# Attention loop of a graph network on one Trainium2 core: ScalarE's evictions moved to the head of each step, the value multiply behind the transposes, and a lag of four steps instead of three

## The chip, the cores and the metric

The kernel runs on one core of one Trainium2 chip. The metric is the device time of one execution, in microseconds (us). Before the change the median of three runs is 636.21 us (635.42 to 637.33).

## The reference

The input is 512 nodes with 512 channels and 16384 edges. One transformer layer with sparse attention (8 heads of 64 channels) and a feed-forward part comes first, then a two-layer relational graph network, with layer norms around them. The part that the change touches is the attention over edges:

```
q = (z @ Wq + bq).reshape(L, H, D); k, v likewise
scores = einsum('ehd,ehd->eh', q[row], k[col]) * scale + bias
p = exp(scores - segment_max(scores, row)[row])
alpha = p / segment_sum(p, row)[row]
out = segment_sum(alpha[:, :, None] * v[col], row)
x = x + out.reshape(L, C) @ Wo + bo
```

## The kernel before, in words

The kernel turns the sparse attention into a dense one. An earlier stage adds up, in the large tile `dense` (view `mats`), a 512 by 512 matrix of edge weights for each head. Attention then works on whole rows of nodes: a **step** is one pair of heads (of 4 pairs) and one block of 128 rows (of 4 blocks), so there are `STEPS` = 16 steps, numbered 0 to 15. Steps 0 to 3 belong to pair 0, steps 4 to 7 to pair 1, and so on. All engines run their own program in their own order, and semaphores tie them together.

For step j the work goes through these hands:

- TensorE, `scores(j)` (L1049, L1053): the scores of two heads into two of the banks 0 to 3 (two steps fit), and a bf16 matmul that pushes pairs without an edge away. It waits until the exponentials of step j-2 have read the banks (`exp_done`).
- VectorE, `largest(j)` (L824): the extreme of each row of both heads.
- ScalarE, `exponentials(j)` (L567, two instructions): into the tile `exps` (part of `pool_mem`), which holds four steps. From step 4 on it also waits until TensorE has turned step j-4 (`prob_mm`).
- VectorE, `weigh` (L830): times the edge weights, with the row sums; `invert` (L836); then `scale` (L841) normalizes the odd head, and ScalarE's `scaled(j)` (L573) the even one.
- TensorE, `turn_probs(j)` (L1072): four transposes for each head into banks 4 and 5. There is one bank for each head, so each half waits until ScalarE has emptied the same half of step j-1 (`prob_ev`).
- ScalarE, `probs_turned(j)` (L583, two instructions): empties the two banks into the SBUF tile of turned rows (`ring` for pairs 0 and 2, `pool_mem` for 1 and 3).
- TensorE, `values(pair)` (L1084), once in four steps: turned rows times v. It waits for all eight evictions of its pair. ScalarE's `heads_out` (L589) empties the result, and `heads_product(pair)` (L1093, whose matmuls are recorded at L928) multiplies it by Wo.

Each of TensorE's and ScalarE's programs is one loop over i, written by hand. In iteration i the scores and exponentials are those of step i, and turning and eviction are those of step j = i - `LAG`. ScalarE's `scaled` and VectorE's `weigh`, `invert` and `scale` are two, one and two steps behind. At i = 16 TensorE waits for all exponentials (banks 0 to 3 are reused by `heads_product`), and from there the pipeline drains: the last turns and values stand between the products with Wo. After that come the layer norm, the feed-forward part and the graph network, which the change leaves alone. SyncE starts the loads of later weights when `inverted` or `value_mm` reach certain counts: W1 after `values(2)`, whose tile `ring` it reuses.

Of the kernel before, what the change touches and what calls it, by code (L numbers as in the profile page):

```python
# [68 lines left out]
TINY = 1e-37  # L69
PAIRS = H // 2  # L70
STEPS = PAIRS * NC
LAG = 3
TILE0, EV0 = RING, 2

COLS = ["L0_gnn_ln1_g", "L0_gnn_ln1_b", "L0_gnn_bq", "L0_gnn_bk", "L0_gnn_ln2_g", "L0_gnn_ln2_b", "L0_gnn_b1"]
# [8 lines left out]
def build(nc, x, src, dst, etype, attr, cols, rows, wq, wk, wv, wo, w1, w2, basis, att, gates, roots, out):  # L84
# [4 lines left out]
    with ctx:  # L89
# [187 lines left out]
        def exps_of(j, e):  # L277

            return exps[:, (2 * j + e) % H, :]

        def probs_of(h):

            return (even_probs, odd_probs)[h // 2 % 2][:, h % 2]
# [178 lines left out]
        def _(act):  # L462
# [92 lines left out]
            def counts_turned(t, c):  # L555

                act.wait_ge(counts_mm, NC * t + c + 1)
                act.activation(counts_t[t][:, c, :], ps[:, 4 + c, :], ACT.Copy).then_inc(counts_ev, 1)

            def exponentials(j):  # L560

                act.wait_ge(max_ready, j + 1)
                if j >= H // 2:

                    act.wait_ge(prob_mm, 2 * (j - H // 2 + 1))
                for e in range(2):
                    act.activation(exps_of(j, e), ps[:, 2 * (j % 2) + e, :], ACT.Exp, scale=-1.0,  # L567
                                   bias=neg_max[:, j, e:e + 1]).then_inc(exp_done, 1)

            def scaled(j):  # L570

                act.wait_ge(inverted, j + 1)
                act.activation(exps_of(j, 0), exps_of(j, 0), ACT.Copy, scale=inverse[:, j, 0:1]).then_inc(normed[0], 1)  # L573

            def probs_turned(j):

                pair, r = divmod(j, NC)
                if pair >= 2 and r == 0:

                    act.wait_ge(value_mm, pair - 1)  # L580
                for e in range(2):
                    act.wait_ge(prob_mm, 2 * j + e + 1)
                    act.activation(probs_of(2 * pair + e)[:, :, r * P:(r + 1) * P],  # L583
                                   ps[:, 4 + e, :].rearrange("p (c n) -> p c n", c=NC), ACT.Copy).then_inc(prob_ev, 1)

            def heads_out(pair):

                act.wait_ge(value_mm, pair + 1)
                act.activation(heads_t[:, pair, :], ps[:, 6 + pair % 2, :], ACT.Copy).then_inc(head_done, 1)  # L589

            act.activation(gate[:, 0, 0:1], colv[:, 0:1], ACT.Exp, scale=0.0).then_inc(table_in, 1)
            for c in range(NC):
                counts_turned(0, c)
            for i in range(STEPS + LAG + 1):
                if i < STEPS:
                    exponentials(i)
                if i == 0:

                    act.wait_ge(none_ready, NC)
                if i < 2:  # L600
                    counts_turned(1, 2 * i)
                    counts_turned(1, 2 * i + 1)
                if 2 <= i < STEPS + 2:
                    scaled(i - 2)
                j = i - LAG
                if j >= NC and j % NC == 0:
                    heads_out(j // NC - 1)
                if 0 <= j < STEPS:
                    probs_turned(j)
            for c in range(NC + 2):  # L610
                if c < NC:
                    root_of_variance(1, c)
# [303 lines left out]
        def _(pe):  # L916
# [139 lines left out]
            def turn_counts(t):  # L1056

                for c in range(NC):
                    if t == 1:
                        pe.wait_ge(counts_ev, c + 1)  # L1060
                    for r in range(NC):
                        last = nc.tensor.transpose(ps[:, 4 + c, r * P:(r + 1) * P], mats[:, r, H + t, c * P:(c + 1) * P], ident[:, :])
                    last.then_inc(counts_mm, 1)

            def turn_probs(j):

                for e in range(2):
                    pe.wait_ge(normed[e], j + 1)
                    if j >= 1:
                        pe.wait_ge(prob_ev, 2 * j + e - 1)  # L1070
                    for c in range(NC):
                        last = nc.tensor.transpose(ps[:, 4 + e, c * P:(c + 1) * P], exps_of(j, e)[:, c * P:(c + 1) * P], ident[:, :])  # L1072
                    last.then_inc(prob_mm, 1)
# [21 lines left out]

            for i in range(STEPS + LAG + 1):
                if i < STEPS:
                    scores(i)
                if i < TYPES:
                    turn_counts(i)  # L1100
                if i == LAG:
                    pe.wait_ge(counts_ev, TYPES * NC)
                j = i - LAG
                if i == STEPS:

                    pe.wait_ge(wo_in, 16)
                    pe.wait_ge(exp_done, 2 * STEPS)
                if j >= NC and j % NC == 0:
                    values(j // NC - 1)
                if 0 <= j < STEPS:  # L1110
                    turn_probs(j)
                if STEPS <= i < STEPS + PAIRS - 1:
                    heads_product(i - STEPS)
            heads_product(PAIRS - 1)
# [93 lines left out]
```

## Time and profile before

| what | us |
|---|---|
| median of three runs | 636.21 |
| the profiled execution | 637.04 |
| its span in the trace | 635.3 |
| stretch from the scores of step 4 to those of step 15 | 43.30 |
| stretch from the scores of step 15 to the end of the last product with Wo | 29.29 |

The profile shows one execution. PE is TensorE's matmuls, PEld its weight loads, DVE VectorE, ACT ScalarE, SPq SyncE's queue. In a list in order of time, each row gives start, duration, engine, line, operation, output<-input and count; what stands in brackets is the idle time of that engine just ahead of the row and who ended it. Rows of one kind that follow each other are merged, so "x2" is a pair. Matmuls overlap and their ends are modelled, so distances are taken from start to start.

### The profile page before, as it was taken

To read this page: it belongs to the slowest core of one execution; us is meant where nothing else is said; L and a number is where in the kernel's file an instruction comes from. 1 tells how busy PE (TensorE), PEld (TensorE's weight loads), DVE (VectorE), ACT (ScalarE), POOL (GpSimd) and SP (SyncE) were. 2 spreads that over 40 slices of the span, in tenths; PEclk is the share of its full clock that TensorE was granted. 3 is DMA by queue.
4 is the path that set the end of the run, shared out by engine and by line. 5 is a ranking of instruction groups with operands and counts; after the bars stand their busy time and mean duration, and the time that the engine had idled before them with its cause. 6 is when DMAs were issued, how large, how long until landed. Compare 5 with 4: busy or idle time off the path is not lost.

```text
span 635.3 us, 6678 instructions
## 1 busy us (share of the span) xinstructions
PE 540.2 (85%) x2018; PEld 249.3 (39%) x2023; DVE 304.6 (48%) x760; ACT 210.0 (33%) x464; POOL 251.6 (40%) x211
## 2 busy tenths in 40 slices
PE   3657988895666699999988888969999999999996
PEld 0112322221210375555544333528844444444442
DVE  7982862005600188898996876355033201330033
ACT  0223111000000698778725876425210120001200
POOL 9377777777562699999940000000000000000000
PEclk9767999999778699999997999998999999999999
DMA  8995999999699900000000301971000000000001
GB/s 315 403 416 210 407 403 384 388 390 400 251 412 418 343 2 2 1 1 2 1 2 0 133 1 60 259 228 50 1 0 1 0 0 1 1 0 1 0 17 50
DMA packets 25586, 94.50 MB, mean 149 GB/s; under 512 B 4176, under 2 KB 6608, under 8 KB 18768
## 3 DMA queue, kind: packets, MB, share of 16 engines
q1 hardware_dynamic: 20880, 89.63, 37.2%
q0 software_dynamic: 4384, 4.43, 2.0%
q8 instruction: 16, 0.26, 0.2%
q14 instruction: 18, 0.15, 0.1%
q10 hardware_dynamic: 288, 0.03, 0.0%
HBM read 84.41 MB, written 9.67 MB: 148 GB/s over the span
## 4 chain that ended last, share of the span: by engine, by line
PE 67%; DMA 14%; DVE 9%; ACT 5%; issue 3%; another core or an unknown queue 1%; SPq 0%; DVEq 0%; ACTq 0%
PE ps L928 32%; PE ps L1039 16%; DMA ring<-whole 9%; PE ps L950 6%; DMA ring<-left 5%; PE ps L1127 4%; PE ps L1084 2%; PE ps L1049 2%; DVE dense L810 2%; PE ps L1072 1%; DVE dense L777 1%; DVE dense L662 1%; DVE neg_max L824 1%; ACT pool_mem L567 1%; PE ps L923 1%
## 5 line engine op out<-in xcount | busy, mean ns | idle before, releaser
L446 POOL DMA_INDIRECT edge_rows<-pool_mem x128 | 123.9, 968 | 53.6 <-issue 45.0
L810 DVE TENSOR_TENSOR dense<-ps,dense 128x160 f32 x384 | 103.1, 320 | 58.3 <-PE ps L1039 56.9
L950 PE MATMUL ps<-ring,wrows 128*32 128x512 f32 x576 | 92.5, 702 | 34.7 <-DMA ring<-whole 31.4
L1039 PE MATMUL ps<-ring,pool_mem 128*128 128x320 f32 x384 | 113.9, 450 | 6.1 <-ACT pool_mem L546 3.9
L292 POOL TENSOR_TENSOR ring<-pool_mem 128x1280 f32<-128x1280 f32 x48 | 110.8, 2335 | 17.7 <-PE ps L950 16.0
L1039 PEld LDWEIGHTS ps<-ring,pool_mem 128*128 128x128 f32 x384 | 67.7, 192 | 52.7 <-DVE dense L810 28.1
L928 PE MATMUL ps<-dense,qk 128*128 128x512 f32 x192 | 83.1, 592 | 0.0
L537 ACT ACTIVATE ring<-iota_f,pool_mem 128x128 f32<-128x128 f32 x192 | 61.2, 390 | 1.6
L950 PEld LDWEIGHTS ps<-ring,wrows 128*32 128x32 f32 x576 | 18.3, 118 | 98.9 <-DMA ring<-whole 38.1
L928 PEld LDWEIGHTS ps<-dense,qk 128*128 128x128 f32 x192 | 36.2, 190 | 44.0 <-issue 44.0
L928 PE MATMUL ps<-dense 128*128 128x512 f32 x96 | 46.6, 630 | 4.6 <-ACT dense L484 4.6
L493 ACT ACTIVATE wrows<-ps 128x512 f32<-128x512 f32 x16 | 9.6, 603 | 114.5 <-PE ps L950 102.5
L546 ACT ACTIVATE pool_mem<-ring 128x512 f32<-128x512 f32 x48 | 30.1, 627 | 18.3 <-PE ps L1039 18.3
L928 PEld LDWEIGHTS ps<-dense 128*128 128x128 f32 x96 | 18.1, 199 | 32.6 <-issue 32.6
L636 ACT ACTIVATE pool_mem<-ps,gate 128x512 f32<-128x512 f32 x16 | 11.0, 687 | 59.1 <-PE ps L928 59.1
L928 PE MATMUL ps<-pool_mem,ring 128*128 128x512 f32 x64 | 29.0, 596 | 1.6 <-ACT pool_mem L636 1.6
L911 DVE TENSOR_TENSOR x<-ps,qk 128x512 f32<-128x512 f32 x4 | 2.8, 692 | 56.6 <-PE ps L928 56.6
L899 DVE TENSOR_TENSOR qk<-ps,wrows 128x512 f32<-128x512 f32 x4 | 2.8, 692 | 54.9 <-PE ps L928 54.9
L928 PE MATMUL ps<-pool_mem,dense 128*128 128x512 f32 x64 | 28.8, 592 | 0.0
L1127 PE MATMUL ps<-qk,ring 128*128 128x256 f32 x128 | 28.7, 387 | 0.0
L928 PE MATMUL ps<-dense,pool_mem 128*128 128x512 f32 x64 | 28.0, 592 | 0.0
L824 DVE TENSOR_REDUCE neg_max<-ps 128x2 f32<-128x1024 f32 x16 | 19.6, 1223 | 17.2 <-PE ps L1053 17.2
(145 smaller groups left out, 522.7 us busy)
## 6 DMA issues: line engine op xcount, KB each, us to landing
ring<-whole SPq DMA_DIRECT2D x48, 1024.0 KB, 9.0
ring<-left SPq DMA_DIRECT2D x16, 768.0 KB, 8.3
w_rows<-wrows SPq DMA_DIRECT2D x16, 256.0 KB, 8.1
dense<-w_rows SPq DMA_DIRECT2D x16, 256.0 KB
edge_rows<-dense POOLq DMA_DIRECT2D x2, 1296.0 KB, 10.4
pool_mem<-edge_rows SPq DMA_DIRECT2D x1, 2160.0 KB, 12.4
edge_rows<-pool_mem POOLq DMA_INDIRECT x128
dense<-w SPq DMA_DIRECT2D x4, 512.0 KB, 5.3
```

The costliest lines, as they stand in the source:

```text
L292: eng.tensor_tensor(batch_of(rhs, b).rearrange("p s (a r) -> p s a r", r=BIN), edges[:, own, 1:1 + NM].unsqueeze(3).to_broadcast([P, BATCH ...
L446: pool.indirect_dma_start(out=edge_rows, out_offset=bass.IndirectOffsetOnAxis(ap=edge_idx[:, j:j + 1], axis=0), in_=fields[:, j, :], in_of ...
L537: act.activation(apart[:, b % 2 * BATCH + k, :], iota_f[:, :], ACT.Abs, scale=-1.0, bias=edges[:, s, 0:1]).then_inc(apart_ready, 1)
L546: act.activation(batch_of(targets, b), apart[:, half:half + BATCH, :], ACT.Relu, scale=-1.0, bias=1.0)\
L810: dve.tensor_tensor(to, got[:, own], to, ALU.add).then_inc(added, 1)
L824: dve.tensor_reduce(neg_max[:, j, :], ps[:, bank:bank + 2, :], AX, ALU.min).then_inc(max_ready, 1)
L928: last = mm(ps[:, bank, :], l, r, start=start and i == 0, stop=stop and i == len(pairs) - 1)
L950: last = mm(ps[32 * q:32 * q + 32, 4 + bank, :], att_blk[:, layer, v].rearrange("p t i -> p (t i)"), ring[:, k, block * C:(block + 1) * C] ...
L1039: mm(ps[:, s % SLOT_BANKS, 0:SLOT_W], targets[:, turn, :], rhs[:, turn, :], start=True, stop=True).then_inc(slot_mm, 1)
L1049: mm(ps[:, 2 * (j % 2) + e, :], q_t[own, pair, r * P:(r + 1) * P], k_t[own, pair, :], start=True, stop=False)
L1084: last = mm(ps[D * e:D * e + D, 6 + pair % 2, :], v[:, c, h * D:(h + 1) * D], probs_of(h)[:, c, :], start=c == 0, stop=c == NC - 1)
L1127: last = mm(ps[:, m % 4, own], w1_sb[:, c, m * P:(m + 1) * P], z2_t[:, c, own], start=c == 0, stop=c == NC - 1)
```

## The change

Three edits. `LAG` goes from 3 to 4, for TensorE and ScalarE alike. In ScalarE's loop `probs_turned(j)` moves from the end of an iteration to its head, ahead of `exponentials(i)`. In TensorE's loop `turn_probs(j)` moves ahead of `values(j // NC - 1)`.

```diff
-LAG = 3
+LAG = 4
...
             for i in range(STEPS + LAG + 1):
+                j = i - LAG
+                if 0 <= j < STEPS:
+                    probs_turned(j)
                 if i < STEPS:
                     exponentials(i)
...
                 if 2 <= i < STEPS + 2:
                     scaled(i - 2)
-                j = i - LAG
                 if j >= NC and j % NC == 0:
                     heads_out(j // NC - 1)
-                if 0 <= j < STEPS:
-                    probs_turned(j)
...
                     pe.wait_ge(exp_done, 2 * STEPS)
+                if 0 <= j < STEPS:
+                    turn_probs(j)
                 if j >= NC and j % NC == 0:
                     values(j // NC - 1)
-                if 0 <= j < STEPS:
-                    turn_probs(j)
                 if STEPS <= i < STEPS + PAIRS - 1:
                     heads_product(i - STEPS)
```

No instruction is added or removed on any engine. VectorE's and SyncE's programs are the same row for row.

ScalarE around the first `heads_out` (L589), before the change. L567 are the exponentials, L573 is `scaled`, L583 are evictions of turned rows; the place begins at the exponentials of step 6:

```order
L567 ACTIVATE pool_mem<-ps,neg_max 128x512 [waits prob_mm,max_ready]
L567 ACTIVATE pool_mem<-ps,neg_max 128x512
L573 ACTIVATE pool_mem<-pool_mem,inverse 128x512 [waits inverted]
L583 ACTIVATE ring<-ps 128x4x128 [waits prob_mm] x2
L567 ACTIVATE pool_mem<-ps,neg_max 128x512 [waits prob_mm,max_ready]
L567 ACTIVATE pool_mem<-ps,neg_max 128x512
L573 ACTIVATE pool_mem<-pool_mem,inverse 128x512 [waits inverted]
L589 ACTIVATE qk<-ps 128x512 [waits value_mm]
L583 ACTIVATE pool_mem<-ps 128x4x128 [waits prob_mm] x2
```

The same engine with the change, from the last eviction of pair 0 (step 3) on:

```order
L583 ACTIVATE ring<-ps 128x4x128 [waits prob_mm] x2
L567 ACTIVATE pool_mem<-ps,neg_max 128x512 [waits prob_mm,max_ready]
L567 ACTIVATE pool_mem<-ps,neg_max 128x512
L573 ACTIVATE pool_mem<-pool_mem,inverse 128x512 [waits inverted]
L583 ACTIVATE pool_mem<-ps 128x4x128 [waits prob_mm] x2
L567 ACTIVATE pool_mem<-ps,neg_max 128x512 [waits prob_mm,max_ready]
L567 ACTIVATE pool_mem<-ps,neg_max 128x512
L573 ACTIVATE pool_mem<-pool_mem,inverse 128x512 [waits inverted]
L589 ACTIVATE qk<-ps 128x512 [waits value_mm]
```

Step 3 is evicted between the `scaled` of step 4 and the exponentials of step 7 in both programs, since the earlier place in the iteration and the fourth step of lag cancel on this engine. What moved is `heads_out` alone: it comes one step later, behind the exponentials of step 8 and not those of step 7.

TensorE around the first multiply by v (L1084), before. L1049 and L1053 are the scores, L1072 the transposes; the first two rows are the scores of step 7:

```order
L1049 MATMUL ps<-qk 128x512 x2
L1053 MATMUL ps<-none,no_edge 128x512 x2
L1084 MATMUL ps<-ring,v 64x512 x8
L1072 MATMUL ps<-ident,pool_mem 128x128 x8
L1049 MATMUL ps<-qk 128x512 x2
L1053 MATMUL ps<-none,no_edge 128x512 x2
L1072 MATMUL ps<-ident,pool_mem 128x128 x8
```

The same place with the change; the first three rows are the scores of step 7 and the transposes of step 3, the next two the scores of step 8:

```order
L1049 MATMUL ps<-qk 128x512 x2
L1053 MATMUL ps<-none,no_edge 128x512 x2
L1072 MATMUL ps<-ident,pool_mem 128x128 x8
L1049 MATMUL ps<-qk 128x512 x2
L1053 MATMUL ps<-none,no_edge 128x512 x2
L1072 MATMUL ps<-ident,pool_mem 128x128 x8
L1084 MATMUL ps<-ring,v 64x512 x8
```

One more step of scores stands ahead of the transposes of each step, and between the last transposes of a pair and its multiply there now stand the scores and the transposes of the next step.

TensorE behind the scores of step 15 (first two rows), before, down to the last product with Wo (L928):

```order
L1049 MATMUL ps<-qk 128x512 x2
L1053 MATMUL ps<-none,no_edge 128x512 x2
L1084 MATMUL ps<-ring,v 64x512 x8
L1072 MATMUL ps<-ident,pool_mem 128x128 x16
L928 MATMUL ps<-ring,qk 128x512 x4
L1072 MATMUL ps<-ident,pool_mem 128x128 x8
L928 MATMUL ps<-ring,qk 128x512 x4
L1072 MATMUL ps<-ident,pool_mem 128x128 x8
L928 MATMUL ps<-ring,qk 128x512 x4
L1084 MATMUL ps<-pool_mem,v 64x512 x8
L928 MATMUL ps<-ring,qk 128x512 x4
```

The same with the change:

```order
L1049 MATMUL ps<-qk 128x512 x2
L1053 MATMUL ps<-none,no_edge 128x512 x2
L1072 MATMUL ps<-ident,pool_mem 128x128 x16
L1084 MATMUL ps<-ring,v 64x512 x8
L928 MATMUL ps<-ring,qk 128x512 x4
L1072 MATMUL ps<-ident,pool_mem 128x128 x8
L928 MATMUL ps<-ring,qk 128x512 x4
L1072 MATMUL ps<-ident,pool_mem 128x128 x8
L928 MATMUL ps<-ring,qk 128x512 x4
L1072 MATMUL ps<-ident,pool_mem 128x128 x8
L1084 MATMUL ps<-pool_mem,v 64x512 x8
L928 MATMUL ps<-ring,qk 128x512 x4
```

The sixteen transposes that stand together are now those of steps 11 and 12, and the wait for all exponentials falls between them; before it stood ahead of those of step 13, with the multiply of pair 2 and the transposes of step 12 in front of it. The last multiply now follows the last transposes directly, without a product with Wo in between.

## Rows read from the trace of the kernel before

**Rows 1.** The page's span and its busy time by engine.

```profile
span 635.3 us, 6678 instructions
PE 540.2 (85%) x2018; PEld 249.3 (39%) x2023; DVE 304.6 (48%) x760; ACT 210.0 (33%) x464; POOL 251.6 (40%) x211
```

**Rows 2.** Stretch: length, busy PE, PEld, DVE, ACT, POOL; granted clock, DMA share, GB/s.

```profile
349.96:393.26 43.30, 35.99 (x184) 16.13 (x187) 31.28 (x76) 32.41 (x57) 0.00 (x0) 1.00 0.16 55
393.26:422.55 29.29, 26.80 (x103) 11.77 (x102) 12.04 (x32) 12.82 (x22) 0.00 (x0) 1.00 0.81 240
```

**Rows 3.** Waits of TensorE, 349 to 423 us: total, times, longest.

```profile
PE ps L1072 <- ACT ring L583: 3.1, 4, 1.3
PE ps L1084 <- ACT ring L583: 2.2, 2, 1.4
PE ps L1072 <- ACT pool_mem L573: 1.7, 1, 1.7
```

**Rows 4.** Order of time, two plain steps of the loop.

```profile
351.53 1.08 ACT L583 ACTIVATE ring<-ps 128x512 f32<-128x512 f32 x2
352.26 1.12 PE L1072 MATMUL ps<-ident,pool_mem 128*128 128x128 f32 x8 [0.64 <-ACT ring L583]
353.31 1.13 PE L1049 MATMUL ps<-qk 64*128 64x512 f32 x4
355.01 1.23 DVE L824 TENSOR_REDUCE neg_max<-ps 128x2 f32<-128x1024 f32 x1 [0.45 <-PE ps L1053]
356.27 1.26 ACT L567 ACTIVATE pool_mem<-ps,neg_max 128x512 f32<-128x512 f32 x2 [0.50 <-DVE neg_max L824]
358.04 1.08 ACT L583 ACTIVATE ring<-ps 128x512 f32<-128x512 f32 x2
```

**Rows 5.** Order of time, the first multiply by v and behind it.

```profile
362.34 3.65 PE L1084 MATMUL ps<-ring,v 128*64 128x512 f32 x16 [0.85 <-ACT ring L583]
365.92 1.09 PE L1072 MATMUL ps<-ident,pool_mem 128*128 128x128 f32 x8
366.94 1.13 PE L1049 MATMUL ps<-qk 64*128 64x512 f32 x4
368.65 1.22 DVE L824 TENSOR_REDUCE neg_max<-ps 128x2 f32<-128x1024 f32 x1 [4.22 <-PE ps L1053]
369.41 1.13 PE L1049 MATMUL ps<-qk 64*128 64x512 f32 x4
369.91 1.26 ACT L567 ACTIVATE pool_mem<-ps,neg_max 128x512 f32<-128x512 f32 x2 [2.21 <-DVE neg_max L824]
371.47 1.22 DVE L824 TENSOR_REDUCE neg_max<-ps 128x2 f32<-128x1024 f32 x1
```

**Rows 6.** Order of time: exponentials of step 3, scores of step 13.

```profile
349.76 1.26 ACT L567 ACTIVATE pool_mem<-ps,neg_max 128x512 f32<-128x512 f32 x2 [0.94 <-DVE neg_max L824]
...
386.40 1.13 PE L1049 MATMUL ps<-qk 64*128 64x512 f32 x4
```

**Rows 7.** Order of time, TensorE in the drain.

```profile
399.90 1.09 PE L1072 MATMUL ps<-ident,pool_mem 128*128 128x128 f32 x8
...
410.96 3.60 PE L928 MATMUL ps<-ring,qk 128*128 128x512 f32 x8
...
414.49 3.65 PE L1084 MATMUL ps<-pool_mem,v 128*64 128x512 f32 x16
...
418.85 3.70 PE L928 MATMUL ps<-ring,qk 128*128 128x512 f32 x8 [0.70 <-ACT qk L589]
```

**Rows 8.** TensorE's wait at the loop's start: total, times, longest.

```profile
PE ps L1049 <- DVE dense L810: 2.4, 1, 2.4
```

**Rows 9.** The stretches behind that wait, columns as in group 2.

```profile
334.00:336.00 2.00, 1.72 (x4) 0.51 (x4) 1.52 (x3) 0.00 (x0) 0.00 (x0) 0.50 0.00 0
340.00:342.00 2.00, 2.00 (x10) 0.82 (x9) 0.00 (x0) 1.77 (x4) 0.00 (x0) 0.86 0.00 0
```

**Rows 10.** The load of W1: issues, KB, median us to landing.

```profile
ring<-w SPq DMA_DIRECT2D x1, 2048.0 KB, 15.0
```

## The prediction

> **What bounds the kernel now.** I read the page first: TensorE is busy 85% of the span and no other engine over half [rows 1]. That is a mean over stages, so I asked which wait ends last in the attention loop, the only part touched. The table by stretch gives the loop proper, from the scores of step 4 to those of step 15: 43.30 us, TensorE busy 35.99, VectorE 31.28, ScalarE 32.41, clock at full speed, 1.00 [rows 2]. Nobody is full. The list of waits says what TensorE waited for there: before transposes and before the multiply by v mostly for ScalarE's evictions (3.1 and 2.2 us), once, at the start, for a scaled row (1.7 us) [rows 3].
>
> The list in order of time shows the ring that sets the pace [rows 4]. An eviction starts at 351.53, frees half a bank, and the transposes start at 352.26; scores can only follow them in TensorE's program, at 353.31; the reduction starts at 355.01, the exponentials at 356.27, and behind them and `scaled` the next-but-one eviction at 358.04. So two steps take 6.51 us, 3.26 each. Each engine alone needs less. VectorE does a step in 371.47 - 368.65 = 2.82 us, and ScalarE, which has the exponentials, `scaled` and two evictions to do, showed about the same where it was fed. TensorE does scores and transposes back to back in 369.41 - 366.94 = 2.47 us, plus 3.58 us (362.34 to 365.92) once in four steps for the multiply [rows 5].
>
> The multiply makes it worse. It stands ahead of the transposes and behind the eviction of the step just turned. While it runs, VectorE has nothing to reduce: it idles 4.22 us [rows 5]. From the scores of step 9 (369.41) to those of step 13 (386.40) four steps take 16.99 us [rows 5, 6], where TensorE's own work is 4 x 2.47 + 3.58 = 13.46.
>
> **What the change does.** On ScalarE the eviction moved forward in the iteration and the lag of one more step cancel: each eviction stands between the same exponentials as before. Only `heads_out` is later. TensorE is the engine that changes. Scores of step i now stand ahead of the transposes of step i-4, where those of step i-1 stood. Scores wait for exponentials of step i-2 and no longer sit behind a transpose that waits for the eviction of the current round, and the multiply finds its eviction a whole step old. The ring above is cut: the eviction that lets step i-4 be turned came at the head of the previous round. What is left of it: scores at S, transposes done at S + 2.5 to 2.6, second eviction about 0.6 later, exponentials (1.26 us) and back to scores of step i+2: about 4.5 us for two steps, less than VectorE's 5.64. So VectorE sets plain steps, at 2.82, and TensorE the steps with a multiply.
>
> **The sum, by starts of scores.**
>
> - Step 4: before 349.96, after the 1.7 us wait for the scaled row, which now stands behind these scores [rows 2, 3]. After: 348.3.
> - Step 5 follows the exponentials of step 3, which start at 349.76 and take 1.26 [rows 6]: 351.1. Steps 6, 7 and 8 at VectorE's 2.82 each: step 8 at 359.5.
> - Iteration 8 has scores, transposes, multiply: 2.47 + 3.58 = 6.05, so step 9 at 365.6 against 369.41. Gain 3.8.
> - Steps 9 to 13: TensorE back to back, 13.46 against 16.99. Gain 3.5. VectorE fits only just: behind a multiply its reductions start late and run at 2.82 against TensorE's 2.47, and scores of the fourth step need exponentials that end within 0.1 us of TensorE's turn.
> - Steps 13 to 15: 2 x 2.47 = 4.94 against 393.26 - 386.40 = 6.86 [rows 2, 6]. Gain 1.9. The loop gives 9.2; step 15 starts at about 384.1.
>
> The drain gives some back. It was 29.29 us from the scores of step 15 [rows 2]. The wait for all exponentials now has only one turn in front of it and not a multiply of 3.6 us. The reduction of step 13 starts 1.71 us after its scores (368.65 - 366.94), that of step 15 two VectorE steps later, at 7.35; plus 1.26 to the exponentials [rows 4] and 1.3 for them: 9.9 behind the scores of step 13, 5.0 behind those of step 15. TensorE would be free at 2.5, so it idles 2.5. Then: four turns of 1.02 (365.92 to 366.94) [rows 5], the multiply 3.58, three products with Wo at 414.49 - 410.96 = 3.53; a new wait of some 0.7, since the last multiply follows the last transposes directly and needs both their evictions (a pair takes 1.08 [rows 4], its first half under the transposes); multiply to product 418.85 - 414.49 = 4.36; last product 3.70 [rows 7]. Sum 5.0 + 4.1 + 3.6 + 10.6 + 0.7 + 4.4 + 3.7 = 32.1, against 29.29: loss 2.8. As a check, the transposes at 399.90 [rows 7] stood behind the multiply of pair 2; that multiply now ends at 384.1 + 5.0 + 1.0 + 3.6 = 393.7.
>
> Net 9.2 - 2.8 = 6.4. The working rounded the turn up (0.96 where TensorE doesn't wait), so I take 6.5. The profiled execution took 637.04 us, with a span of 635.3: it becomes 630.5. The median of the runs shown is 0.8 lower, 636.21, so the forecast is **629.7 us**.
>
> **What is costed at nothing.** `heads_out` a step later: its result is wanted by a product only in the drain, by pair 2's bank reuse not before step 12. W1's load starts behind the multiply of pair 2, 15.0 us to landing [rows 10]; both it and its use move forward by about 6 us, and it is used after the layer norm, over 30 us later. Without that cover each us late would count. The stages behind the loop are unchanged and start earlier by the gain.
>
> **Bounds.** Above: if TensorE loses all its idle time in the loop, 43.30 - 35.99 = 7.3, and the 1.7 ahead of it, and the drain costs nothing, the gain is 9.0: 627.2. Below: no gain in the loop and 2.8 lost in the drain: 639.0.
>
> **Rivals.**
>
> - *ScalarE held up by its own queue* (0.13). The eviction of step i-4 stands ahead of the exponentials of step i, and its transposes now stand behind the scores of step i. If TensorE is late, ScalarE waits with exponentials ready to go. By the rows the second eviction ends about 3.2 us behind the scores, the reduction 2.97 (1.71 + 1.26): 0.2 to 0.5 us in each step behind a multiply. If this and VectorE's 2.82 together set all steps of the loop, four steps take 6.05 + 3 x 2.82 = 14.5 and 0.4 more per step: some 2.2 us less gain over the last seven steps, 631.9. For it: TensorE at 2.47 and VectorE at 2.82 are close. Against: two steps need only 4.5 of 5.64. The Trainium skill, "TensorE: Matmul & The Clock Gate", section "Architectural detail", says that ScalarE's queue is a strict first-in, first-out, while TensorE's lets weight loads go ahead; by that rule a waiting eviction can't be passed, and the time would be this rival's.
> - *The clock falls in the new wait* (0.10). At the start of the loop TensorE waited 2.4 us behind a thinly used stretch [rows 8], and the granted clock was then 0.50, the 1.2 GHz level, at 334 to 336, and at 340 to 342 back to 0.86 on the mean [rows 9]. The new wait before step 12's transposes, 2.5 us, is as long. If the clock falls there for as long, about 6.5 us at half speed, some 3.3 us are lost: 633.0. Against it: TensorE works without a gap ahead of this wait. The same page of the Trainium skill, section "HAM oscillation", warns that TensorE is throttled again behind long waits and that the next stretch begins cold; this rule speaks against a version with one longer wait in place of many short ones.
> - *The drain is free* (0.07). If the handoffs at the end are shorter than the sum, gain 8 to 9: 628.
> - *The loop doesn't tighten* (0.06). Something else than the eviction holds the scores, such as handoffs between the four engines that each grow once none has slack; then only the drain's 2.8 us is left: 639.0. It decides from a loop gain under 0.9 us on (slower by 0.3%). For it: in a loop of about 36 us all three are 87% busy or more (31.28 of 36 for VectorE). Against: the wait rows name the eviction.
> - *Gain and drain cancel* (0.04): loop gain between 1 and 4.6: about 636.
>
> **The numbers.** The forecast has 0.60, with a range of its own of 628.3 to 631.3. 0.3% is 1.9 us, about what measurement of this kernel can tell. Faster are the forecast, the queue, the clock and the free drain, 0.90; same 0.04; slower 0.06. The range reaches from the bound of the free drain to the fallen clock, 627.2 to 633.2, and leaves out some 1.5 in 10.
>
> **What would show it.** In the trace after: step 9's scores about 3.8 us earlier, 13.5 between scores of steps 9 and 13, no TensorE wait for L583 in the loop, VectorE's idle ahead of L824 only behind a multiply, a wait of 2.5 us before transposes behind the scores of step 15, and one of 0.7 before the last multiply. Wrong it would be if ScalarE's L583 waits for L1072 by more than half a us in each step, or if the clock of the stretch after step 15 is under 1.00.

## The result and the profile after

The changed kernel takes 626.25 us (median of four runs, 624.99 to 628.68), the kernel before 635.91 in the same set. The ratio is 0.9849 with a 95% interval of 0.9815 to 0.9883: a gain of 9.7 us, or 7.4 to 11.8. The forecast was 629.7, with a range from 627.2 to 633.2. The direction is right, the size is not. A few single runs were over 1.5% slower than the fastest of their kernel, and the means and ratios given here leave them out.

The page of the profile after, lines that answer to [rows 1]:

```profile
span 624.5 us, 6683 instructions
PE 536.7 (86%) x2023; PEld 248.7 (40%) x2023; DVE 303.7 (49%) x760; ACT 208.8 (33%) x464; POOL 252.3 (40%) x211
```

The same two stretches as in [rows 2], with the same columns. The first runs from the scores of step 4 to those of step 15, the second from there to the end of the last product with Wo. The third row is the start of the loop, from the first scores to those of step 3:

```profile
342.57:378.28 35.71, 34.62 (x187) 16.96 (x187) 31.78 (x80) 31.62 (x57) 0.00 (x0) 1.00 0.18 61
378.28:411.56 33.28, 29.36 (x111) 13.22 (x110) 12.72 (x32) 13.77 (x25) 0.00 (x0) 0.95 0.77 240
331.60:339.88 8.28, 8.28 (x50) 4.86 (x50) 6.16 (x10) 5.96 (x12) 0.00 (x0) 1.00 0.00 0
```

For comparison the same start in the kernel before:

```profile
334.28:345.58 11.30, 10.96 (x50) 6.72 (x51) 6.16 (x10) 6.29 (x12) 0.00 (x0) 0.72 0.00 0
```

The loop proper went from 43.30 us to 35.71, with TensorE busy 34.62 of them. The drain went from 29.29 to 33.28. These two are the change. The start of the loop does not belong to it: the same instructions take 11.30 us at a mean clock of 0.72 in one trace and 8.28 at 1.00 in the other. The first scores also stand 2.68 us earlier (331.60 against 334.28), behind stages whose programs are the same.

TensorE's waits in the loop and the drain, total, times, longest. They answer to [rows 3]:

```profile
PE ps L1072 <- ACT pool_mem L567: 2.5, 1, 2.5
PE ps L1049 <- ACT pool_mem L567: 2.1, 5, 1.0
PE ps L1084 <- ACT pool_mem L583: 0.7, 1, 0.7
PE ps L928 <- ACT qk L589: 0.7, 1, 0.7
```

The waits for evictions (L583) in the loop are gone. Before the change they came to 8.4 us in loop and drain, since two rows of the same list belong to them beside those in [rows 3]:

```profile
PE ps L1072 <- ACT pool_mem L583: 1.7, 2, 1.3
PE ps L1084 <- ACT pool_mem L583: 1.4, 1, 1.4
```

One stays in the drain, 0.7 us, ahead of the last multiply. New is the wait for all exponentials, 2.5 us, and TensorE now waits for single exponentials (L567) ahead of scores, 2.1 us in all. ScalarE's evictions wait for transposes twice in the loop of the changed kernel, 1.4 us each, behind a multiply:

```profile
ACT ring L583 <- PE ps L1072: 1.4, 1, 1.4
ACT pool_mem L583 <- PE ps L1072: 1.4, 1, 1.4
```

The order of time shows plain steps, then a multiply, TensorE alone, answering to [rows 5, 6]:

```profile
351.00 1.13 PE L1049 MATMUL ps<-qk 64*128 64x512 f32 x4 [0.27 <-ACT pool_mem L567]
...
353.82 1.13 PE L1049 MATMUL ps<-qk 64*128 64x512 f32 x4 [0.28 <-ACT pool_mem L567]
...
356.29 3.65 PE L1084 MATMUL ps<-ring,v 128*64 128x512 f32 x16
359.87 1.13 PE L1049 MATMUL ps<-qk 64*128 64x512 f32 x4
...
373.34 1.13 PE L1049 MATMUL ps<-qk 64*128 64x512 f32 x4
```

Steps 7 and 8 are 2.82 us apart, the pace of VectorE. Steps 9 to 13 take 373.34 - 359.87 = 13.47 us against 16.99 before, and steps 13 to 15 take 4.94 (378.28, from the rows by stretch, less 373.34). VectorE's idle time ahead of its reductions is now only behind a multiply, 1.81 us behind the first where [rows 5] had 4.22:

```profile
361.58 1.23 DVE L824 TENSOR_REDUCE neg_max<-ps 128x2 f32<-128x1024 f32 x1 [1.81 <-PE ps L1053]
```

The drain, TensorE, answering to [rows 7]:

```profile
383.30 1.06 PE L1072 MATMUL ps<-ident,pool_mem 128*128 128x128 f32 x8 [2.48 <-ACT pool_mem L567]
384.30 5.35 PE L1084 MATMUL ps<-ring,v 128*64 128x512 f32 x16
389.58 3.70 PE L928 MATMUL ps<-ring,qk 128*128 128x512 f32 x8
...
401.73 1.04 PE L1072 MATMUL ps<-ident,pool_mem 128*128 128x128 f32 x8
403.51 3.65 PE L1084 MATMUL ps<-pool_mem,v 128*64 128x512 f32 x16 [0.74 <-ACT pool_mem L583]
407.86 3.70 PE L928 MATMUL ps<-ring,qk 128*128 128x512 f32 x8 [0.70 <-ACT qk L589]
```

The multiply of pair 2 takes 5.28 us from start to start, every other one 3.6. The stretches around it, columns as in [rows 2], suggest why: the granted clock, third from the end, falls to 0.5 (the 1.2 GHz level) behind the wait and is back at 1.00 from 388 on.

```profile
384.00:386.00 2.00, 2.00 (x10) 0.72 (x10) 1.93 (x7) 1.69 (x3) 0.00 (x0) 0.64 0.77 239
386.00:388.00 2.00, 2.00 (x8) 0.58 (x6) 1.93 (x4) 0.00 (x0) 0.00 (x0) 0.51 1.06 247
388.00:390.00 2.00, 2.00 (x9) 0.58 (x6) 0.85 (x2) 0.30 (x1) 0.00 (x0) 1.00 0.98 207
```

Below, **the stretch** is the time from the start of the scores of step 3 to the start of the last product with Wo, the part that the change can touch. It was 418.85 - 345.58 = 73.27 us and is 407.86 - 339.88 = 67.98. That is 5.3 us, not 9.7. The experiments had two things to explain: how the 5.3 us come about, and where the other 4.4 are from.

### The profile page after: what moved, and what is told of

It reads as the page before. It is cut to its first block, busy times and chain, and to the rows that moved or that the text cites. A ratio compares the mean times of both kernels' runs of the same rounds, so it can differ in the third digit from the quotient of the medians.

```text
span 624.5 us, 6683 instructions
## 1 busy us (share of the span) xinstructions
PE 536.7 (86%) x2023; PEld 248.7 (40%) x2023; DVE 303.7 (49%) x760; ACT 208.8 (33%) x464; POOL 252.3 (40%) x211
## 4 chain that ended last, share of the span: by engine, by line
PE 67%; DMA 16%; DVE 9%; ACT 5%; issue 2%; SPq 0%; DVEq 0%; ACTq 0%
PE ps L928 32%; PE ps L1039 16%; DMA ring<-whole 15%; PE ps L950 6%; PE ps L1127 5%; PE ps L1084 3%; DVE dense L810 2%; PE ps L1049 2%; DVE dense L777 1%; DVE dense L662 1%; PE ps L1072 1%; ACT pool_mem L567 1%; DMA ring<-left 1%; PE ps L923 1%; ACT ring L583 1%
## 5 line engine op out<-in xcount | busy, mean ns | idle before, releaser
L928 PE MATMUL ps<-dense,qk 128*128 128x512 f32 x192 | 83.1, 592 | 0.0
L928 PEld LDWEIGHTS ps<-dense,qk 128*128 128x128 f32 x192 | 36.2, 190 | 44.0 <-issue 44.0
L928 PE MATMUL ps<-dense 128*128 128x512 f32 x96 | 45.9, 622 | 4.6 <-ACT dense L484 4.6
L928 PEld LDWEIGHTS ps<-dense 128*128 128x128 f32 x96 | 17.9, 197 | 32.1 <-issue 32.1
L928 PE MATMUL ps<-pool_mem,ring 128*128 128x512 f32 x64 | 29.0, 596 | 1.6 <-ACT pool_mem L636 1.6
L928 PE MATMUL ps<-pool_mem,dense 128*128 128x512 f32 x64 | 28.8, 592 | 0.0
L928 PE MATMUL ps<-dense,pool_mem 128*128 128x512 f32 x64 | 28.0, 592 | 0.0
L1127 PEld LDWEIGHTS ps<-qk,ring 128*128 128x128 f32 x128 | 25.1, 197 | 3.6
```

Of the source, the lines that this page charges most:

```text
L928: last = mm(ps[:, bank, :], l, r, start=start and i == 0, stop=stop and i == len(pairs) - 1)
L1127: last = mm(ps[:, m % 4, own], w1_sb[:, c, m * P:(m + 1) * P], z2_t[:, c, own], start=c == 0, stop=c == NC - 1)
```

## Experiments

### Both kernels again

No edit in either. First pass:

> The kernel before once more, unchanged. Theory A (own effect plus a shifted clock): the loop from the scores of step 3 to the end of the last product with Wo takes 77.0 us again, and the stretch ahead of it differs from the first trace by up to 6 us, as untouched code did between the two traces (345.58 against 339.88 to the scores of step 3). Theory B (the 5.7 us ahead of the loop are fixed by the program): step 3's scores stand again within 0.5 us of 345.6 and the time is within 0.2% of 636.

> The changed kernel once more. Both theories: from the scores of step 3 to the last product 71.7 us, of it 33.3 in the drain. Theory A: step 3's scores may stand anywhere between 339 and 346 us, and the ratio to the kernel before over five rounds lies nearer to the 5.3 us of the loop and drain (0.992) than to 0.985. Theory B: step 3 at 339.9 within 0.5 us and a ratio of 0.985.

The kernel before: median 634.52 us of 12 runs, ratio 1.000 (0.9971 to 1.0029) to its own runs. The stretch is 73.26 us again, but the scores of step 3 stand at 340.29 and not 345.58. The 5.7 us ahead of the loop are not fixed by the program, as theory A had it. The start of the loop here, TensorE's first scores and those of step 3:

```profile
332.00 1.13 PE L1049 MATMUL ps<-qk 64*128 64x512 f32 x4 [2.39 <-DVE dense L810]
...
340.29 1.13 PE L1049 MATMUL ps<-qk 64*128 64x512 f32 x4
```

The wait ahead of the first scores is 2.39 us as in [rows 8], and the clock stayed at 1.00 this time. The changed kernel: 629.14 us (6 runs), ratio 0.9903 (0.9866 to 0.9939), stretch 67.98. That is 6.2 us faster, and not 9.7. Theory A expected a ratio nearer to 0.992 than to 0.985, and got it here. Later passes, each on another chip:

> The changed kernel a third time, to tell how much of the first result's 9.7 us is the change. Theory A (5.3 us from loop and drain, the rest the chance state of the stages ahead): stretch from the scores of step 3 to the last product 68.0 us, ratio to the kernel before about 0.991. Rival (the change also speeds the stages ahead of it): ratio 0.985 again.

> The changed kernel again, beside three kernels that are the same up to the scores of step 4. Theory A' (nothing ahead of the loop depends on the change, the times scatter by 2 to 3 us from run to run): scores of step 3 anywhere from 339.9 to 345.6 us, and over all its timed runs the gain moves from 7.7 towards 5.3 us. Rival F (the changed kernel reaches the loop earlier for a fixed reason): scores of step 3 within 0.5 us of 340.2 for the fourth time, and the gain stays near 8.

> The kernel before again. Theory A': scores of step 3 anywhere from 339.9 to 345.6, stretch to the last product 73.3, ratio 1.00. Rival F: scores of step 3 later than 341.

Third time: 627.18 us, ratio 0.9872 (0.9843 to 0.9901). Fourth: 628.84, ratio 0.9877 (0.9843 to 0.9912). The stretch is 67.98 each time, and the scores of step 3 stand at 340.26 and 339.64. The kernel before: 635.55, ratio 1.0001 (0.9971 to 1.0031), stretch 73.28, step 3 at 345.31. So the ratio did not settle at 0.991 as theory A had it: two of three repeats lie in between. Four traces of the changed kernel reach step 3 within 0.7 us of each other, close to what rival F said (339.64 is just below the bounds of both theories), and the kernel before is spread over 5.3.

### Something behind the loop

Both kernels with 16 transposes that feed nothing at TensorE's very end; up to there each is the same program as before.

```diff
             for n in range(NC):
                 aggregate(n)
+            for _ in range(16):
+                nc.tensor.transpose(ps[:, 0, 0:P], ident[:, :], ident[:, :])
```

> The changed kernel with 16 idle transposes of the identity (about 1.1 us of TensorE, after its last useful matmul, where nobody waits for it). Up to there the program is the changed kernel's, instruction for instruction. The loop's stretch is 68.0 us. Theory A' (the early start of the loop in the changed kernel is chance of one program, not the change): scores of step 3 may leave 339.6 to 340.3 us, and the time goes towards 630.2 (5.3 under the kernel before). Rival F (the loop's new order itself makes the front faster): 340 again and 627.8.

> The kernel before with the same 16 idle transposes at TensorE's end. Stretch 73.3 us. Theory A': time within 1.5 us of 635.5 either way, as each program scatters around the value that its loop gives. Rival F: 635.5 within 0.7.

The changed kernel with the appendix: 630.53 us (12 runs), ratio 0.9921 (0.9886 to 0.9956). Its scores of step 3 stand at 346.14 us. So the new order of the loop and a late start go together, too: in the trace the early start is gone, and the gain over the kernel before in the same pass is 4.7 us, where the changed kernel had 6.1 to 9.6 in its four sets. That is what theory A' expected (5.3) and not F. The stretch was expected to be 68.0 and came out at 66.28, a miss that is explained by one row:

```profile
389.56 1.06 PE L1072 MATMUL ps<-ident,pool_mem 128*128 128x128 f32 x8 [2.48 <-ACT pool_mem L567]
390.56 3.65 PE L1084 MATMUL ps<-ring,v 128*64 128x512 f32 x16
394.14 3.70 PE L928 MATMUL ps<-ring,qk 128*128 128x512 f32 x8
```

The wait is 2.48 us as ever, and this time the clock did not fall behind it. The kernel before with the appendix: 634.11 us, ratio 1.0009 (0.9980 to 1.0038), stretch 73.29. The pair differs by 5.1 us of mean. (Sixteen such transposes take 1.91 us in the traces, not the 1.1 of the expectation; nothing rests on it.)

### Filling the wait at the loop's start

```diff
+FILLERS = 16
...
+            for _ in range(FILLERS):
+                nc.tensor.transpose(ps[:, 7, 0:P], ident[:, :], ident[:, :])
             pe.wait_ge(slot_added, NS)
             def scores(j):
```

> The kernel before with 16 idle transposes of the identity into an unused bank, in TensorE's wait of 2.4 us ahead of the first scores. They feed nothing. Theory C (the clock's fall at 334 us is what cost 3 us there): the granted clock stays 1.00 from 330 to 342, the stretch from first scores to those of step 3 takes 8.3 us and not 11.3, and the time is about 3 us under the kernel before. Theory B' (that fall comes from elsewhere, for instance from the phase at which the loop is reached): the clock falls as before and the time is the same within 1 us.

> The changed kernel with the same 16 idle transposes. Its clock did not fall there, so theory C expects the time of the changed kernel within 1 us, and a difference of 5.3 us to the kernel before with the same transposes, which would be the change's own effect. If the difference stays near 9.7 us, the part ahead of the loop comes from somewhere else than the clock at its start.

The kernel before, filled: 633.12 us (12 runs), ratio 0.9972 (0.9938 to 1.0006); clock 1.00 throughout and 8.28 us from the first scores to those of step 3. But the unfilled kernel had 8.29 in one of its traces too, so the filler can only save what the fall costs on the average, and the interval (0 to 4 us saved) holds both theories. This run does not decide. The changed kernel, filled: 627.24 (5 runs), ratio 0.9874 (0.9836 to 0.9912), stretch 67.98. By its time it neither gained nor lost. Step 3 stood at 342.33 us there and at 344.64 in the kernel before, filled. Over all 19 traces at hand the start of the loop took 8.3 us in twelve, the two filled ones among them, and 9.8 to 11.3 in seven, on both sides of the change. With ten of 17 unfilled traces at 8.3, two filled ones at 8.3 do not show that the filler did it.

### Filling the wait in the drain

```diff
+FILLERS = 16
...
                 if i == STEPS:
                     pe.wait_ge(wo_in, 16)
+                    pe.wait_ge(head_done, 2)
+                    for _ in range(FILLERS):
+                        nc.tensor.transpose(ps[:, 7, 0:P], ident[:, :], ident[:, :])
                     pe.wait_ge(exp_done, 2 * STEPS)
```

> The changed kernel with 16 idle transposes of the identity into an unused bank, inside TensorE's wait of 2.5 us for all exponentials; the wait itself stays as long. They feed nothing. Theory D (the fall of the clock behind that wait costs 1.7 us): the granted clock stays 1.00 from 380 to 392, the multiply of pair 2 takes 3.6 us and not 5.3, and the stretch from the scores of step 3 to the last product with Wo is 66.3 us (changed kernel 67.98). Rival (the multiply is slow for another reason, such as the loads that run then): it stays at 5.3 and the stretch at 68.0.

> The changed kernel with the filled wait again. Its stretch of 66.3 us makes it 7.0 faster than the kernel before by the loop and drain alone: theory A' expects 628.4 us, that is 1.0 to 2.4 under the changed kernel, if the stages ahead scatter alike. Rival F: no faster than the changed kernel, since that one has an early start of its own.

The drain of this kernel, TensorE alone; L1110 are the fillers, and line numbers stand one to three higher than in the kernel before:

```profile
384.95 1.91 PE L1110 MATMUL ps<-ident 128*128 128x128 f32 x16
387.56 1.09 PE L1073 MATMUL ps<-ident,pool_mem 128*128 128x128 f32 x8 [0.69 <-ACT pool_mem L568]
388.58 3.65 PE L1085 MATMUL ps<-ring,v 128*64 128x512 f32 x16
```

The transposes of step 12 start no earlier, 4.98 us behind the scores of step 15 (5.02 unfilled), and the multiply takes 3.59 us. The clock stays at 1.00 from 384 to 392. The stretch is 66.27 and 66.26 us, expected 66.3. So the long multiply was the clock, 1.7 us of it, and not the loads that ran beside it: they run here too. Times are 628.80 and 628.21 us, ratios 0.9911 (0.9878 to 0.9945) and 0.9878 (0.9836 to 0.9920). The times do not show the saving: in the pass that ran both, the mean is 628.5 us against the changed kernel's 627.9, so the 1.0 to 2.4 us that theory A' expected did not come, and rival F's "no faster" did.

### Shortening the drain

The first version moves the wait for all exponentials behind the multiply of pair 2; the second also takes each of the first three products one turn later.

```diff
-                if i == STEPS:
-                    pe.wait_ge(wo_in, 16)
-                    pe.wait_ge(exp_done, 2 * STEPS)
                 if 0 <= j < STEPS:
                     turn_probs(j)
                 if j >= NC and j % NC == 0:
                     values(j // NC - 1)
+                if i == STEPS:
+                    pe.wait_ge(wo_in, 16)
+                    pe.wait_ge(exp_done, 2 * STEPS)
-                if STEPS <= i < STEPS + PAIRS - 1:
-                    heads_product(i - STEPS)
+                if STEPS < i < STEPS + PAIRS:
+                    heads_product(i - STEPS - 1)
```

> The changed kernel, but TensorE waits for all exponentials only ahead of the first product with Wo, behind the transposes of step 12 and the multiply of pair 2, which do not touch the banks concerned. If the drain's loss is this wait and the clock that falls in it: the wait shrinks from 2.5 to about 0.8 us (for the eviction of step 11's second half), the clock stays 1.00, the multiply takes 3.6, and the stretch from the scores of step 3 to the last product is 64.6 us. If the transposes of step 12 have to wait for scaled rows just as long, it stays near 68.

> As late_wait, and each of the first three products with Wo one turn later, so that the third stands again between the last transposes and the last multiply. The 0.74 us wait for the last eviction should go: stretch 63.8 us, 4.2 less than the changed kernel and 9.5 less than the kernel before; ratio to the kernel before about 0.985.

> The version with the late wait and late products again: stretch 63.9 us, 9.4 under the kernel before, so 626.0 us by theory A', and a ratio of 0.985 to the kernel before; 4.1 us under the changed kernel by the stretch.

The drain with both, TensorE from the transposes of step 12 on:

```profile
385.13 1.12 PE L1072 MATMUL ps<-ident,pool_mem 128*128 128x128 f32 x8 [0.89 <-ACT ring L583]
386.18 3.65 PE L1084 MATMUL ps<-ring,v 128*64 128x512 f32 x16
...
399.31 3.60 PE L928 MATMUL ps<-ring,qk 128*128 128x512 f32 x8
402.84 3.65 PE L1084 MATMUL ps<-pool_mem,v 128*64 128x512 f32 x16
```

The late wait alone: stretch 64.73 us (expected 64.6), the wait 0.89 instead of 2.48, the clock at 1.00; 626.72 us, ratio 0.9858 (0.9792 to 0.9924). With the late products: stretch 63.88 both times (expected 63.8), and the wait ahead of the last multiply is gone; 624.56 and 628.07 us, ratios 0.9843 (0.9796 to 0.9890) and 0.9853 (0.9813 to 0.9894). By its stretch this version beats the changed kernel by 4.1 us and the kernel before by 9.4. By times its mean is 0.9 us under the changed kernel's in the one pass that ran both (627.0 against 627.9), which the scatter of the runs does not settle.

### One part at a time

Lag of four with ScalarE's new place, but the multiply ahead of the transposes:

```diff
+                if j >= NC and j % NC == 0:
+                    values(j // NC - 1)
                 if 0 <= j < STEPS:
                     turn_probs(j)
-                if j >= NC and j % NC == 0:
-                    values(j // NC - 1)
```

> The changed kernel with the multiply by v ahead of the transposes again (lag of four and ScalarE's order kept). Theory A (most of the gain is the ring being cut, the place of the multiply adds 1 to 2 us): stretch from the scores of step 3 to the last product 69.8 us, since ScalarE's next eviction waits behind the multiply and holds the exponentials. Rival (the multiply's place is what matters): 72 to 73 us, as in the kernel before (73.3).

631.20 us, ratio 0.9932 (0.9896 to 0.9967), stretch 69.46, expected 69.8. The clock fell in this drain too: the wait was 2.99 us and the multiply of pair 2 took 5.28. From the scores of step 3 to those of step 15 it takes 39.54 us (47.68 before, 38.40 with the whole change), so in the loop itself the multiply's place adds only 1.1 us.

The multiply behind the transposes and nothing else, lag of three:

```diff
-                if j >= NC and j % NC == 0:
-                    values(j // NC - 1)
                 if 0 <= j < STEPS:
                     turn_probs(j)
+                if j >= NC and j % NC == 0:
+                    values(j // NC - 1)
```

> The kernel before with the multiply by v moved behind the transposes and nothing else. The ring of 6.5 us for two steps stays, so theory A expects little: stretch 72.8 us against 73.3. Rival (the place of the multiply is what starved VectorE): 70 us or less.

636.91 us, ratio 1.0015 (0.9984 to 1.0045), stretch 73.04, expected 72.8. The waits of TensorE for evictions are still there, 8.1 us where the kernel before had 8.4:

```profile
PE ps L1072 <- ACT ring L583: 4.5, 6, 1.3
PE ps L1072 <- ACT pool_mem L583: 3.6, 3, 1.3
```

The lag alone:

```diff
-LAG = 3
+LAG = 4
```

> The kernel before with the lag of four alone; evictions stay at the end of ScalarE's iteration, the multiply ahead of the transposes. Then the exponentials of step i wait until step i-4 is turned, and that turn waits for the eviction that ended the iteration before: eviction to turn 0.7, turn 1.1 and its handoff, exponentials 1.2, scaled 0.6, a ring of some 3.5 us for one step. Theory A expects the stretch from step 3's scores to the last product at about 81 us, 8 slower than the kernel before (73.3): a ratio of 1.012. Rival (the lag alone takes TensorE's wait away): 70 us or less.

645.93 us, ratio 1.016 (1.013 to 1.019): 10 us slower than the kernel before. The stretch is 84.27 us, expected 81. One round of its loop, TensorE and ScalarE in order of time:

```profile
354.86 1.08 ACT L583 ACTIVATE ring<-ps 128x512 f32<-128x512 f32 x2
355.59 1.12 PE L1072 MATMUL ps<-ident,pool_mem 128*128 128x128 f32 x8 [1.00 <-ACT ring L583]
...
356.81 1.26 ACT L567 ACTIVATE pool_mem<-ps,neg_max 128x512 f32<-128x512 f32 x2 [0.87 <-PE ps L1072]
...
357.96 0.72 ACT L573 ACTIVATE pool_mem<-pool_mem,inverse 128x512 f32<-128x512 f32 x1
358.57 1.08 ACT L583 ACTIVATE ring<-ps 128x512 f32<-128x512 f32 x2
```

The ring goes eviction, transposes, exponentials, `scaled`, eviction, and takes 358.57 - 354.86 = 3.71 us for a single step, where the kernel before had 6.51 for two. ScalarE waits for TensorE's transposes in its exponentials, since `exps` holds four steps and the step to be overwritten must be turned. The expectation had 3.5 for this ring and fell 3.3 us short. Of these, 1.4 us are again the clock: behind a wait of 3.19 us in the drain it stands at 0.51 (402 to 404 us), and the multiply of pair 2 takes 5.03 us from start to start:

```profile
402.51 5.10 PE L1084 MATMUL ps<-ring,v 128*64 128x512 f32 x16 [3.19 <-ACT ring L583]
407.54 1.09 PE L1072 MATMUL ps<-ident,pool_mem 128*128 128x128 f32 x8
```

 ScalarE's edit is thus no cosmetic one: with a lag of four it is what keeps the order of evictions and exponentials as it was. ScalarE's place with a lag of three was not run.

## Why the prediction was right or wrong

**The ring and its cutting: right.** Evictions no longer hold TensorE in the loop. Undone piece by piece, neither the place of the multiply alone (73.04 us of stretch) nor the lag alone (84.27) brings the gain; lag and ScalarE's place together bring 3.8 us of it (69.46), the multiply's place the other 1.5 (67.98). The rival of ScalarE's queue cost nothing that shows: its evictions waited 1.4 us behind each multiply, more than the 0.2 to 0.5 of the forecast, and not at all in plain steps, and steps 9 to 13 still took 13.47 us, TensorE's own work.

**The sum of the loop: right.** Step 5 onward at 2.82 us, 13.46 between steps 9 and 13 (measured 13.47), 4.94 between 13 and 15 (measured 4.94). Counted from the scores of step 3, step 15 came 47.68 us later before and 38.40 after. That is 9.3 us of gain where the sum had 9.2. The upper bound was wrong all the same: it allowed at most 9.0 for the loop and the wait ahead of it, less than the sum's own 9.2, since it took the 35.99 us of busy TensorE as work that stays. With the same instructions it was busy 34.62 us after the change.

**The drain: mis-sized.** The loss was put at 2.8 us, and it is 4.0 (33.28 against 29.29). The wait is as forecast, transposes of step 12 at 5.02 us behind the scores of step 15 where 5.0 was worked out, and so is the 0.74 ahead of the last multiply. Two terms missed. Without a fall of the clock the drain takes 31.58 us (trace with the appendix) where the sum had 32.1: a product with the turn behind it takes 4.3 to 4.4 us from start to start, not 3.53 + 1.02, so the loss is 2.3 by this alone. On top comes the clock's fall behind the wait, 1.7 us, which was a rival with 0.10 and a price of 3.3, and whose sign, a clock under 1.00 behind step 15, came: 0.95. It happened in all four traces of the changed kernel, in those with the filled start, with the multiply first and with the lag alone, and not in that with the appendix. The chance was far too low and the price twice too high: the fall lasted 3 to 4 us here, not the 6.5 of [rows 9].

The reason given against this rival rested on a misreading. The stretch ahead of the first wait, at the loop's start, was called thinly used, so that TensorE's dense work ahead of the new wait looked like protection. It was not thin; of the 5 us to 330 TensorE was busy 4.89 in the kernel before:

```profile
325.00:330.00 5.00, 4.89 (x18) 2.63 (x16) 4.32 (x17) 0.00 (x0) 0.00 (x0) 1.00 0.01 2
```

"TensorE: Matmul & The Clock Gate" of the Trainium skill, section "HAM oscillation", warns that TensorE is throttled again in a long wait and that the next stretch begins cold. The traces of the changed kernel agree in kind, with a shorter wait than in the page's example: behind 2.48 us, 5.28 us for a multiply of 3.58; the trace with the appendix shows the same wait without the fall.

**What failed: the step from the loop to the whole time.** By its own sum the change should have been worth 6.4 us, and in the stretch it was worth less, 5.3, because of the drain. That the measured time came out lower and not higher than forecast has nothing to do with this sum. "The profiled execution took 637.04 us ... it becomes 630.5" took the 345.58 us ahead of the loop as a constant. Under "what is costed at nothing" it names the stages behind the loop and not those ahead of it, and the range reached only as far as the bounds of loop and drain. That stretch is not constant. In traces of kernels that are the same up to there, the scores of step 3 stand anywhere between 339.6 and 346.1 us, and two traces of one program (late products) reach the first scores at 332.03 and 337.23. Of the spread, up to 3.0 us is the clock at the loop's start, 0.50 in [rows 9] and 1.00 in most other traces; the rest comes from the stages ahead. Both scatter parts fell on one side in the first result. The first trace of the kernel before had a late start with a low clock; all four of the changed kernel had an early one. In the first pair of traces the spans differ by 10.8 us: 5.3 stretch, 5.7 start, and -0.2 behind the loop.

Over the four sets of runs that hold both kernels, each set compared within itself, the gain is 8.0 us with a 95% interval of 7.1 to 8.9 (22 runs of the changed kernel; by set 9.6, 6.1, 8.1 and 8.0). The forecast gain of 6.5 lies nearer to this than to the first result, and below either one's interval by a little. That the forecast comes so near is in part luck: the loop and drain alone gave 5.3.

**What stays open.** The changed kernel gains some 2 to 3 us more than its stretch says. The table gives, for each kernel, the stretch measured, the gain that follows from it (73.3 less the stretch), the measured gain over the kernel before within the same pass, with half of its 95% interval, and the number of runs. The passes behind the first result were on different chips, on which the kernel before itself had means from 633.9 to 635.9 us, so only gains within a pass are compared.

```
kernel                                      stretch  follows  measured (half interval)  runs
before, repeats 2 and 3                      73.3      0.0      0.2 (1.1)               24
before, appendix at the end                  73.3      0.0     -0.4 (1.6)               12
before, start filled                         73.3      0.0      1.3 (1.8)               12
multiply behind the transposes, lag 3        73.0      0.2     -0.7 (1.8)               10
lag 4 alone                                  84.3    -11.0    -10.4 (1.1)                4
lag 4 and ScalarE's place, multiply first    69.5      3.8      4.1 (2.1)               10
the changed kernel                           68.0      5.3      8.0 (0.9)               22
changed, start filled                        68.0      5.3      7.3 (1.4)                5
changed, appendix at the end                 66.3      7.0      4.7 (1.7)               11
changed, drain filled                        66.3      7.0      6.2 (1.3)               14
changed, late wait                           64.7      8.5      9.2 (3.7)                3
changed, late wait and late products         63.9      9.4      9.3 (1.8)               12
```

Three rows lie outside their interval: the changed kernel and the one with the filled start are faster than their stretch says, by 2.7 and 2.0 us, and the one with the appendix is slower, by 2.3. The new order of the loop alone does not give the early start. The versions with the appendix, the filled drain, the late wait and the late products are the changed kernel, instruction for instruction, until far behind step 3, and their six traces reach step 3 at 342.1 to 346.1 us, none of them at the 339.6 to 340.3 of the changed kernel, which the kernel before reached once (340.29). So something else differs from program to program by 2 to 3 us in the stages ahead. What it is was not found. Nor do four traces speak for all runs: the profiled executions of the changed kernel took 626.1 to 626.8 us, all of its runs 624.6 to 631.0. That the clock did not fall in the drain of the appendix run is open in the same way.

## What to carry to other kernels

Where several engines pass work around, write down the ring with its start times: the pace is the ring's length over the steps that it spans, and moving an operation helps only if it takes a wait out of the ring. A lag and the places in the iteration have to be chosen together. The lag alone cost 10 us here, and with ScalarE's place and TensorE's order it gained 5 in the stretch. Then look at the drain, where the extra lag is paid back: a wait there can be moved behind work that doesn't need it. And look at the part ahead of the change in more than one profile, and compare within one pass, before a gain of 1% is booked to anything.

## What the runs showed of the hardware

The granted clock fell behind waits of only 2.4 to 3.2 us with dense matmuls ahead of them, in some executions and not in others: at the loop's start (2.4 us) in seven of 17 traces without the filler, in the changed kernel's drain (2.48 us) in four of four, with the appendix not. Each fall cost 1.4 to 3.0 us. With sixteen idle transposes (1.91 us) in the wait the clock stayed at 1.00 in both traces where the drain was filled, where it did so in one of the eight traces in which such a wait (2.48 to 3.19 us) stood unfilled in the drain. And stages whose programs are the same brought the loop's step 3 anywhere between 339.6 and 346.1 us, from trace to trace. Sixteen idle transposes behind the changed kernel's last useful matmul went with a start of the loop 6 us later in the one trace taken, and whether the one causes the other was not tried further.
